# A fourth buffer of stacked queries in the first cross attention, and two reorderings in the feed-forward

## The edit

`QBUF` goes from 3 to 4. In `feed_forward` on GpSimd, the reciprocal deviation of tiles 2 to 7 is computed ahead of the low parts that are made for the next layer, where it stood behind them. On ScalarE, in the steps that do both, the high part of the gated product of the step before is copied ahead of the high part of a weight piece, where it was copied behind it.

```diff
@@ cross_narrow @@
-        NP, QBUF, RING = 4, 3, 3
+        NP, QBUF, RING = 4, 4, 3
@@ feed_forward, gpsimd @@
                 for t in range(2, TILES):
+                    self.norm_rstd(pool, n, t)
                     if ahead and t == 2:
                         pool.wait_ge(c_hi, 1)
...
                         g_.tensor_tensor(mr[1][0:rows, :, :], m_raw[0:rows, :, :], mr[0][0:rows, :, :].bitcast(F32), ALU.subtract)\
                             .then_inc(m_lo, 1)
-                    self.norm_rstd(pool, n, t)
@@ feed_forward, scalar @@
                     a_.activation(gate[:, i % 2, :], pg[:, :], gelu, bias=bias1[:, JC + j:JC + j + 1]).then_inc(g_done, 1)
+                    if i >= 1:
+                        u_high(i - 1)
                     if i + 2 < JC:
                         high(i + 2)
-                    if i >= 1:
-                        u_high(i - 1)
```

## What the kernel has to compute

```python
# L0: every w goes through an 8-bit fake quantisation; 16 heads of 16
x = cross_attn(ln(x), ln(x), q1_w, k1_w, v1_w, o1_w, o1_b) + x
x = cross_attn(ln(x), context, q2_w, k2_w, v2_w, o2_w, o2_b) + x
x = geglu_ff(ln(x), ff1_w, ff1_b, ff2_w, ff2_b) + x
# L1: the same three blocks, 16 heads of 64, plain weights, exact gelu

def layernorm(x, g, b):
    mu = jnp.mean(x, axis=-1, keepdims=True)
    var = jnp.mean((x - mu) ** 2, axis=-1, keepdims=True)
    return (x - mu) * jax.lax.rsqrt(var + EPS) * g + b

def geglu_ff(x, w1, b1, w2, b2):          # FF = 1024
    h = linear(x, w1, b1)
    hidden, gate = jnp.split(h, 2, axis=-1)
    return linear(hidden * jax.nn.gelu(gate), w2, b2)
```

## Baseline

| | before |
|---|---|
| time, median of 3 | 4255.37 us (4243.68 to 4258.28) |
| the profiled execution's own time | 4251.52 us |
| its span | 4249.7 us |
| TensorE matmul busy | 3913.7 us (92%) |
| VectorE / ScalarE / GpSimd busy | 2773.3 / 1839.0 / 1791.5 us |
| TensorE busy, 1060 to 1295 us (first cross attention) | 199.03 of 235 us |
| TensorE busy, 1295 to 1610 us (first feed-forward) | 296.76 of 315 us |
| TensorE busy, 3960 to 4249 us (second feed-forward) | 279.44 of 289 us |
| granted TensorE clock over the span | 0.95 |

### Profiler output for the unedited kernel

How to read it: one execution, slowest core, us unless ns; L and a number is a source line. 1 busy time by engine, 2 the same in 40 slices (tenths; PEclk the granted TensorE clock), 3 DMA queues, 4 the chain that set the end, 5 groups by cost and what they waited for, 6 DMA issues and landing times. The chain is left out here.

```text
span 4249.7 us, 64423 instructions
## 1 busy us (share of the span) xinstructions
PE 3913.7 (92%) x24639; PEld 2600.7 (61%) x24639; DVE 2773.3 (65%) x4577; ACT 1839.0 (43%) x2746; POOL 1791.5 (42%) x1155
## 2 busy tenths in 40 slices
PE   0799999996897997998999999999999979999899
PEld 0633434433456886885666666666666647777787
DVE  6489999982445655445667676766767637665565
ACT  0437777773443233442333333333333324444332
POOL 0269830001112102003777877877787753222200
PEclk9869999997789998997999999999999989999999
DMA  4655334313631104884121111112111010000100
GB/s 124 206 69 74 56 52 48 37 19 63 105 55 49 25 13 147 304 309 148 51 76 51 51 70 56 51 51 75 51 51 69 33 31 10 10 10 1 39 14 20
DMA packets 314598, 294.30 MB, mean 69 GB/s; under 512 B 133277, under 2 KB 237789, under 8 KB 314037
## 3 DMA queue, kind: packets, MB, share of 16 engines
q1 hardware_dynamic: 312052, 282.53, 25.9%
q0 software_dynamic: 2240, 7.66, 0.6%
HBM read 161.26 MB, written 127.28 MB: 68 GB/s over the span
## 5 line engine op out<-in xcount | busy, mean ns | idle before, releaser
L1729 POOL TENSOR_TENSOR f_sums<-f_sums,f_probs 128x1024 f32<-128x1024 f32 x384 | 915.4, 2384 | 154.4 <-ACT f_probs L1848 117.2
L1848 ACT ACTIVATE f_probs<-f_st 128x1024 f32<-128x1024 f32 x512 | 525.0, 1027 | 939.4 <-PE f_st L1894 934.6
L1746 DVE TENSOR_REDUCE f_mx<-f_s 128x1 f32<-128x512 f32 x1024 | 659.8, 686 | 381.3 <-PE f_s L1871 369.9
L1358 DVE TENSOR_REDUCE f_mx<-f_s 128x1 f32<-128x512 f32 x1024 | 638.6, 683 | 51.4 <-PE f_s L1489 29.4
L1469 ACT ACTIVATE f_probs<-f_st 128x512 f32<-128x512 f32 x1024 | 536.0, 601 | 203.9 <-PE f_st L1506 203.6
L1871 PE MATMUL f_s<-f_k,f_q 64*128 64x512 f32 x3072 | 515.0, 415 | 18.5 <-DMA f_k<-k 12.3
L1894 PE MATMUL f_st<-f_q,f_k 64*128 64x512 f32 x3072 | 485.4, 390 | 1.1 <-ACT f_probs L1848 1.0
L1908 PE MATMUL f_acc<-f_probs,f_v 128*64 128x512 f32 x2048 | 465.2, 596 | 0.0
L1871 PEld LDWEIGHTS f_s<-f_k,f_q 64*128 64x128 f32 x3072 | 341.5, 189 | 166.3 <-issue 112.0
L1894 PEld LDWEIGHTS f_st<-f_q,f_k 64*128 64x128 f32 x3072 | 367.0, 184 | 25.4 <-ACT f_probs L1848 3.6
L1506 PE MATMUL f_st<-f_q,f_k 50*128 50x512 f32 x1024 | 334.3, 476 | 7.2 <-ACT f_probs L1469 6.6
(11 more groups left out here) (316 smaller groups left out, 7958.9 us busy)
## 6 DMA issues: line engine op xcount, KB each, us to landing
q<-f_stage SPq DMA_DIRECT2D x80, 512.0 KB, 2.8
k<-f_stage SPq DMA_DIRECT2D x80, 512.0 KB, 2.8
f_q<-q SPq DMA_DIRECT2D x32, 1024.0 KB, 5.0
f_k<-k SPq DMA_DIRECT2D x32, 1024.0 KB, 7.3
v<-f_v_stage SPq DMA_DIRECT2D x64, 256.0 KB, 3.1
f_v<-v SPq DMA_DIRECT2D x32, 512.0 KB, 8.5
f_q<-q SPq DMA_DIRECT2D x96, 128.0 KB, 4.3
f_k<-k SPq DMA_DIRECT2D x96, 128.0 KB, 7.0
```

The costliest lines, as they stand in the source:

```text
L1358: v.tensor_reduce(mx[:, i % 2, c:c + 1], bank[u % 4][:, :], AX_X, ALU.max).then_inc(s_free, 1)
L1729: g_.tensor_tensor(out, out, probs[:, n % NP, :, :], ALU.add).then_inc(sum_done, 1)
L1746: v.tensor_reduce(mx[:, i % 2, c:c + 1], bank[u % 3][:, :], AX_X, ALU.max).then_inc(s_free, 1)
L1848: a_.activation(probs[:, s % NP, :, :], stb[s % 2][:, :, :], ACT.Exp, scale=L.scale).then_inc(p_ready, 1)
```

## Measured

About level: a run takes 0.38% less time than it did.

The changed kernel takes 4235.05 us, the median of 8 runs (4229.09 to 4246.69); the kernel before, run beside it, 4253.49 us (4241.43 to 4258.99). The ratio is 0.9962 with a 95% interval of 0.995 to 0.9975: 0.38% less, some 16 us (the two medians as they stand are 18.4 us apart). The profiled execution has a span of 4235.1 us against 4249.7 us, 14.6 us less.

The account below looks back on a forecast made before the run. TensorE was taken to bound both feed-forwards; 0 + 7.8 + 1 + 6.3, about 15 us, off a median of 4255.4 us gave 4241 us, between 4231 and 4256.

Parts of the forecast that it names:

- The fourth buffer of stacked queries: Cross attention: it only brings loads of tiles 3 to 7 forward, removes no TensorE wait, counted as 0.
- The feared collision of the loads with the small transfers of the maxima: Earlier 256 KB loads of stacked queries might hold up the maxima's transfers by 3 us a tile over five tiles.
- The worst case named with it: Maxima's transfers held up 3 us a tile over five tiles, half of the gain lost: ends at 4262 us.
- The GpSimd part: First feed-forward, tiles 2 and 4: deviation first removes two of three TensorE low-part waits, 7.8 of 8.4 us.
- 1 us of slower matmuls: First feed-forward: matmuls right behind each gap, 0.41 for 0.28 us, may give back some 1 us more.
- The step that failed: First feed-forward, tiles 2 and 4: TensorE's low-part waits, 3.90 us at tile 2, should go; 7.8 us together.
- The part of ScalarE's order: Tile 0, both feed-forwards: TensorE's copy comes some 0.8 us earlier, removing waits of 3.2 and 3.1 us.

## Review

### Why the prediction was right

Forecast was 4241 us, 0.34% less, between 4231 and 4256; measured were 4235.05 us and a ratio of 0.9962 (0.995 to 0.9975).

The main cause of the measured outcome is the order on GpSimd in the first feed-forward. With the reciprocal deviation computed ahead of the low part for the next layer, TensorE's two gaps of 3.90 us ahead of tiles 2 and 4 shrank to 0.96 us, and the two steps around them went from 10.80 and 12.07 us to 6.28 and 6.27 us: 10.3 of the 16.4 us that the feed-forwards gained. With that order alone the same steps took 6.18 and 6.16 us, and the steps that the other order shortens stayed long (kernel 4244.98 us beside 4251.45, an interval that by itself still holds no change). The second cause is ScalarE's order, 6.1 us: with it alone the same steps gave 5.8 us (18.40 us for 21.17 in the first feed-forward, 23.33 for 26.39 in the second; kernel 4245.95 us, an interval that again holds no change), and the two long steps stayed long.

Point by point:

- The fourth buffer of stacked queries was counted as nothing. Alone it gave a ratio of 0.9999 (0.9984 to 1.0014); it lets tile 3's load go out 1.7 us sooner, and no matmul was waiting for that. The feared collision of the loads with the small transfers of the maxima did not show: TensorE has no wait on them beyond tile 0's. (The worst case named with it, 4262 us, adds up to 4263: 4255.4 - 7.5 + 15.)
- The GpSimd part was put at 7.8 us of gaps and 1 us of slower matmuls. Its mechanism was right and both sizes were off, in opposite directions. The gaps gave back 2 x 2.94 = 5.9 us and not 7.8, and the slower matmuls 1.60 + 2.78 = 4.4 us and not 1. The 1 us was the term that was mis-sized most: it had been read from a few matmuls of 0.41 us for 0.28. The whole stretch behind a gap gives the price: the same 27 matmuls took 5.53 us at a granted clock of 0.69 and 6.72 us at 0.54, where they take 3.93 us at 2.4 GHz.
- That a gap of 0.96 us is left at each place was not foreseen. The step that failed is the one that took the whole 3.90 us to go with the wait for the deviation. The normalisation, no longer behind GpSimd's low part, now runs beside it, and took 5.67 us in place of 1.38: one of its four instructions was stopped for 4.3 us. With GpSimd held back until the rows were normalised the four took 1.37 us, and the next instruction of VectorE was stopped in their stead (3.10 us for 0.43). The Trainium skill, "SBUF — State Buffer", section "Who interferes with whom", says that VectorE and GpSimd share a pair of ports as an exclusive lock, that `tensor_scalar` can enter the modes that take it, and that whoever issues first holds it for the whole instruction. This case agrees: GpSimd began 0.23 us ahead, and the stopped instruction lasted 4.70 us beside GpSimd's 4.78; cut in four, GpSimd's instructions of 1.34 us and VectorE's of 1.38 us went by turns.
- The part of ScalarE's order (the copy of the gated product ahead of that of a weight piece) was put at 3.2 + 3.1 us; the steps show 2.95 + 3.14 us. Of the five waits of 0.63 us in the first feed-forward four went. The first stayed, now on VectorE's low part. Each of the four steps gave 0.74 us rather than 0.63, and the two errors nearly cancel.
- Sum: 15 us forecast, 16.4 us in the steps, 18.4 us between the medians. That it comes so close is in part luck: the gaps gave 1.9 us less and the slower matmuls 3.4 us more than they were put at, and the errors partly offset. What remains between steps and medians is of the size by which stretches of the same code differ from one execution to the next: between the feed-forwards the kernel before, the changed one and five that were made by smaller changes took 2328.2 to 2339.9 us, all with the same instructions there.

### What to carry to other kernels

When work of another purpose stands ahead of a short instruction that the next tile needs, put the short one first; but look at what will then run at the same time, as VectorE can be stopped for a whole GpSimd instruction, and this shows as a long busy instruction (here 4.70 us for 0.40), not as idle time. Price a gap of TensorE with the time of the same matmuls behind it at both places, not with the gap alone: here 3.90 us of standing cost 5.5 and 6.7 us, and 0.96 us cost no slower matmul. Ask of a deeper buffer whether the trace shows a wait on what fills it; here there was none past tile 0, and the buffer changed nothing that could be measured.

### What the runs showed of the hardware

- VectorE's `tensor_scalar` of 128x256 took 0.40 us alone and up to 4.70 us beside a GpSimd `tensor_tensor` of 96x2048 (4.78 us). A `scalar_tensor_tensor` with one input in PSUM was not slowed (0.75 us) while GpSimd was busy.
- In four instructions of 96x512 the same GpSimd work took 5.37 us in place of 4.78 while it took turns with VectorE, whose instructions each ended 0.15 to 0.16 us behind GpSimd's.
- Two gaps of TensorE of the same length, 3.90 us, were followed by different granted clocks: 0.69 and 0.54 over the same 27 matmuls. In the two other kernels with GpSimd's old order the second place was also the dearer one (steps of 10.66 and 11.43 us, 10.67 and 11.77 us). What sets the difference stays open.
